# Expert results weighted per slot on ScalarE and added by the scatter into two sums per token

**Profile.** One profiled execution on the slowest core, in us unless ns is written; L12 is line 12 of the kernel. 1 busy time (PEld: TensorE's weight loads), 2 busy tenths in 40 slices (PEclk: granted clock), 3 DMA queues, 4 the chain that ended last, 5 costly groups with the idle time before them and its releaser, 6 DMA issues.

```text
span 401.7 us, 7644 instructions
## 1 busy us (share of the span) xinstructions
PE 314.3 (78%) x1951; PEld 277.9 (69%) x1951; DVE 247.5 (62%) x777; ACT 127.8 (32%) x337; POOL 238.4 (59%) x263
## 2 busy tenths in 40 slices
PE   3979930824977999999999999999999999980000
PEld 1535530514966999999999999899999999970000
DVE  2164678896588556565555555555556555543997
ACT  1312323505332343334433343343344334430000
POOL 2018599955455677777777777677777777730000
PEclk9996965555999999999999999999999999996555
DMA  8999589002122644332333333232323333316992
GB/s 282 225 241 388 171 267 431 39 1 67 53 80 69 178 146 146 119 104 95 105 100 98 97 100 106 81 104 93 106 93 104 100 98 98 102 65 217 360 382 100
DMA packets 30809, 58.35 MB, mean 145 GB/s; under 512 B 5152, under 2 KB 21792, under 8 KB 30560
## 3 DMA queue, kind: packets, MB, share of 16 engines
q1 hardware_dynamic: 21664, 33.08, 25.9%
q0 software_dynamic: 9120, 24.92, 19.4%
HBM read 41.33 MB, written 16.65 MB: 144 GB/s over the span
## 4 chain that ended last, share of the span: by engine, by line
PE 64%; DVE 19%; DMA 7%; issue 4%; POOL 3%; SPq 1%; ACT 1%; DVEq 0%; POOLq 0%; ACTq 0%
PE bank L946 15%; PE bank L934 14%; PE bank L966 9%; PE bank L968 9%; DVE x_sb L800 8%; PE bank L918 5%; DMA h_rows<-h_sb 3%; PE bank L955 2%; PE bank L956 2%; PE bank L827 2%; PE bank L815 2%; DMA h_tile<-h_rows,gather_table 2%; POOL y_rows L377 2%; POOL h_tile L371 2%; DVE tile_hot L651 1%
## 5 line engine op out<-in xcount | busy, mean ns | idle before, releaser
L377 POOL DMA_INDIRECT y_rows<-h_sb,scatter_table x95 | 94.4, 993 | 55.0 <-ACT h_sb L468 51.0
L371 POOL DMA_INDIRECT h_tile<-h_rows,gather_table x95 | 92.5, 974 | 35.3 <-issue 28.0
L934 PE MATMUL bank<-w_large_up,tileT 128*128 x380 | 94.2, 330 | 0.0
L452 ACT ACTIVATE tileT_high<-tileT 128x256 fp32r<-128x256 f32 x95 | 39.6, 417 | 126.9 <-DVE tileT L721 126.9
L946 PE MATMUL bank<-w_high,tileT_high 128*128 x190 | 79.9, 420 | 0.0
L934 PEld LDWEIGHTS bank<-w_large_up,tileT 128*128 128x128 f32 x380 | 65.2, 192 | 5.2
L713 DVE TENSOR_TENSOR tileT_low<-tileT,tileT_high 128x256 fp32r<-128x256 f32 x95 | 40.4, 426 | 45.9 <-ACT tileT_high L452 45.9
L737 DVE COPY hiddenT<-bank 96x128 f32<-96x128 f32 x95 | 27.3, 287 | 58.4 <-PE bank L956 58.2
L966 PE MATMUL bank<-w_large_down,hiddenT 96*128 x190 | 57.3, 382 | 5.7 <-DVE hiddenT L738 5.7
L366 POOL TENSOR_SCALAR row_hot<-iota_half,slot_row,token_value 128x128 f16<-128x128 f16 x48 | 40.8, 862 | 33.2 <-DVE slot_row L600 33.0
L968 PE MATMUL bank<-w_small_down,hiddenT 128*128 x190 | 56.6, 378 | 0.0
(11 more groups left out here) (131 smaller groups left out, 404.9 us busy)
## 6 DMA issues: line engine op xcount, KB each, us to landing
y_back<-y_rows SPq DMA_DIRECT2D x16, 512.0 KB, 7.1
w_large_up<-large_up SPq DMA_DIRECT2D x16, 384.0 KB, 5.4
w_small_up<-small_up SPq DMA_DIRECT2D x1, 4096.0 KB, 14.6
w_large_down<-large_down SPq DMA_DIRECT2D x1, 3072.0 KB, 20.7
xT<-x_blocks SPq DMA_DIRECT2D x4, 512.0 KB, 6.0
w_small_down<-small_down SPq DMA_DIRECT2D x16, 128.0 KB, 5.2
h_rows<-h_sb SPq DMA_DIRECT2D x16, 128.0 KB, 5.2
x_sb<-x_rows SPq DMA_DIRECT2D x16, 128.0 KB, 2.3
```

What stands on the lines that cost most here:

```text
L371: pool.indirect_dma_start(h_tile[:, t % UNROLL, :], None, h_dram[:, :], bass.IndirectOffsetOnAxis(gather_table[:, t:t + 1].bitcast(U32), 0))\
L377: pool.indirect_dma_start(y_dram[:, :], bass.IndirectOffsetOnAxis(scatter_table[:, t:t + 1].bitcast(U32), 0), y_sb[:, t % UNROLL, :], None ...
L452: nc.scalar.activation(tileT_high[:, j % 2, :, :], tileT[:, j % 2, :, :], ACT.Copy)\
L934: pe.matmul(halves[:, :, 0:INTER], tileT[:, j, c, :], w_large_up[:, bass.ds(e, 1), c, :].rearrange("p o (h i) -> p (o h) i", h=2), start=c ...
```

**Old kernel.**

- median of 3 runs: 402.77 us (399.82 to 403.2)
- profiled execution: 403.53 us, span 401.7 us
- TensorE (PE) busy: 314.3 us, 78%
- VectorE (DVE) busy: 247.5 us, 62%
- GpSimd (POOL) busy: 238.4 us, 59%
- ScalarE (ACT) busy: 127.8 us, 32%
- DMA: 58.35 MB, mean 145 GB/s
- mean granted TensorE clock: 0.886

**Reference program.**

```
h = x @ W.T + scale * ((x @ A[idx].T) @ B[idx].T)        # per block of 128 tokens
p = softmax(h @ gate_w.T);  sel = top_k(sigmoid(logits), 4);  w = p[sel] / sum(p[sel])
large = sum_e  w_e * (silu(h @ Wg[e]) * (h @ Wu[e])) @ Wd[e]          # 32 experts, 96 wide
small = sum_c  w_c * (silu(h @ cWg[c]) * (h @ cWu[c])) @ cWd[c]       # 16 chunks, 128 wide, c = e // 2
out = x + large + 0.05 * small
```

**Change tried.** Every row of h is stored with the 32 routing weights of its token behind it (288 numbers instead of 256), so the gather of a tile brings each slot's weight. The weights are computed per group in the first stage. ScalarE's copy of a tile's result out of PSUM becomes a multiplication by that slot's weight; it reads the tile's expert into a register to find the column. The scatter adds to its target in DRAM; even tiles go to one sum and odd tiles to another, and each scatter waits for the one two tiles before it, which went to the same sum. One sum starts as a DRAM-to-DRAM copy of x, the other as zeros. The tail loads both sums in four pieces each, adds them and stores. The rings for h rows and gathered tiles grow from 4 to 8 slots, and the gathers run 5 tiles ahead instead of 4. The slot table is one quarter as wide.

```diff
+    ROW = D + EXPERTS
+    H_RING, H_AHEAD = 2 * UNROLL, UNROLL + 1
+    SUMS = 2
+    PIECES = 4
...
-    h_dram = nc.dram_tensor("h_rows", [TOKENS, D], F32).ap()
-    SPARE = 2 * UNROLL
-    y_dram = nc.dram_tensor("y_rows", [TOP_K * TOKENS + SPARE * P, D], F32).ap()
+    h_dram = nc.dram_tensor("h_rows", [TOKENS, ROW], F32).ap()
+    sum_dram = [nc.dram_tensor(f"sum{i}", [TOKENS + P, D], F32).ap() for i in range(SUMS)]
...
# SyncE
-            with sp.Fori(0, GROUPS) as g:
+            for g in range(GROUPS):
                 for j in range(UNROLL):
-                    b = g * UNROLL + j
-                    load_weights(b)
-                    store_h(b, j)
+                    load_weights(g * UNROLL + j)
+                for j in range(UNROLL):
+                    store_h(g * UNROLL + j)      # also waits for weights_put of its group
             sp.dma_start(w_small_up[:, :, :, :], small_up).then_inc(small_up_loaded, 16)
+            sp.dma_start(sum_dram[0][0:TOKENS, :], x_rows).then_inc(sums_cleared, 16)
+            sp.wait_ge(zero_rows_made, 1)
+            for b in range(BLOCKS):
+                sp.dma_start(sum_dram[1][b * P:(b + 1) * P, :], zero_rows[:, :]).then_inc(sums_cleared, 16)
+            for n in range(SUMS):
+                sp.dma_start(sum_dram[n][TOKENS:, :], zero_rows[:, :]).then_inc(sums_cleared, 16)
...
+            for n in range(PIECES):
+                for i in range(SUMS):
+                    sp.dma_start(back[i][:, n * RUN:(n + 1) * RUN], rows[i][:, n * RUN:(n + 1) * RUN])\
+                        .then_inc(pieces_loaded[n], 16)
+            for n in range(PIECES):
+                sp.wait_ge(out_ready, n + 1)
+                sp.dma_start(out_rows[:, n * RUN:(n + 1) * RUN], sum_back0[:, n * RUN:(n + 1) * RUN])\
+                    .then_inc(out_stored, 16)
# GpSimd
             def scatter(t):
                 pool.indirect_dma_start(
-                    y_dram[:, :], bass.IndirectOffsetOnAxis(scatter_table[:, t:t + 1].bitcast(U32), 0),
-                    y_sb[:, t % UNROLL, :], None).then_inc(scattered[t % UNROLL], 16)
+                    sum_dram[t % SUMS][:, :], bass.IndirectOffsetOnAxis(scatter_table[:, t:t + 1].bitcast(U32), 0),
+                    y_sb[:, t % UNROLL, :], None, compute_op=ALU.add).then_inc(scattered[t % UNROLL], 16)
...
-            for t in range(UNROLL):
+            for t in range(H_AHEAD):
                 gather(t)
+            pool.wait_ge(sums_cleared, 16 * (BLOCKS + 1 + SUMS))
             for t in range(TILES):
-                if t + UNROLL < TILES:
-                    pool.wait_ge(tileT_ready, t + 1)
-                    gather(t + UNROLL)
+                if t + H_AHEAD < TILES:
+                    n = t + H_AHEAD
+                    if n >= H_RING:
+                        pool.wait_ge(tileT_ready, n - H_RING + 1)
+                        pool.wait_ge(down_copied, n - H_RING + 1)
+                    gather(n)
                 pool.wait_ge(down_copied, t + 1)
+                if t >= SUMS:
+                    pool.wait_ge(scattered[(t - SUMS) % UNROLL], 16 * ((t - SUMS) // UNROLL + 1))
                 scatter(t)
# ScalarE, per tile (unrolled instead of a loop)
+                expert = load_expert(t)
...
-                nc.scalar.activation(y_sb[:, j, :], bank[6 + j % 2][:, 0:D], ACT.Copy)\
-                    .then_inc(down_copied, 1)
+                nc.scalar.activation(y_sb[:, t % UNROLL, :], bank[6 + t % 2][:, 0:D], ACT.Copy,
+                                     scale=h_tile[:, t % H_RING, bass.ds(expert + D, 1)]).then_inc(down_copied, 1)
# VectorE, per group in the first stage (count_ranks, weigh(k) and what follows them left out of the loop)
+            def weigh(g):
+                dve.wait_ge(probs_ready, g + 1)
+                link(dve.tensor_tensor(picked[:, :, :], probs[:, :, :], chosen_rows[:, :, :], ALU.mult))
+                dve.sem_inc(probs_read, 1)
+                link(dve.tensor_reduce(sums[:, 1, :], picked[:, :, :], axis=AX_X, op=ALU.add))
+                link(dve.reciprocal(sums[:, 2, :], sums[:, 1, :]))
+                if g >= 2:
+                    dve.wait_ge(h_stored[g - 2], 16 * UNROLL)
+                half = g % 2 * UNROLL
+                dve.tensor_tensor(h_sb[:, half:half + UNROLL, D:ROW], picked[:, :, :],
+                                  over_e(sums[:, 2, :]), ALU.mult).then_inc(weights_put, 1)
# VectorE, tail
-            for b in range(BLOCKS):
-                j = b % BACK
-                dve.wait_ge(y_loaded[j], 16 * (b // BACK + 1))
-                for k in range(TOP_K):
-                    ins = dve.scalar_tensor_tensor(x_sb[:, b, :], y_back[:, j, k, :], route_weight[:, k, b:b + 1],
-                                                   x_sb[:, b, :], ALU.mult, ALU.add)
...
+            for n in range(PIECES):
+                dve.wait_ge(pieces_loaded[n], 16 * SUMS)
+                run = slice(n * RUN, (n + 1) * RUN)
+                dve.tensor_tensor(sum_back0[:, run], sum_back0[:, run], sum_back1[:, run], ALU.add)\
+                    .then_inc(out_ready, 1)
```

More of the change, by code:

```diff
@@ L26 @@
 PE_ENGINE = mybir.EngineType.PE
+ACT_ENGINE = mybir.EngineType.Activation
 AX_X = mybir.AxisListType.X
@@ L94, in moe_kernel @@
         w_small_down = sb("w_small_down", [P, CHUNKS, D])
-        BACK = CHUNKS * KC * 2 * CINTER // (TOP_K * D)
-        with nc.sbuf_tensor("y_back", [P, BACK, TOP_K, D], F32) as y_back:
+        with nc.sbuf_tensor("sum_back1", [P, BLOCKS * D], F32) as sum_back1:
             pass
@@ L125, in moe_kernel @@
             exp_neg = sb_early("exp_neg", [P, UNROLL, EXPERTS])
+            shifted = sb_early("shifted", [P, UNROLL, EXPERTS])
+            probs = sb_early("probs", [P, UNROLL, EXPERTS])
+            picked = sb_early("picked", [P, UNROLL, EXPERTS])
+            sums = sb_early("sums", [P, 3, UNROLL])
+            chosen_rows = sb_early("chosen_rows", [P, UNROLL, EXPERTS])
             score = sb_early("score", [P, UNROLL, EXPERTS + 8 - TOP_K])
@@ L144, in moe_kernel @@
             iota_half = sb_late("iota_half", [P, P], F16)
-            empty_value = sb_late("empty_value", [P, COLUMNS])
-            zeros = sb_late("zeros", [P, TOP_K * COLUMNS], F16)
+            empty_value = sb_late("empty_value", [P, 1])
+            zeros = sb_late("zeros", [P, P], F16)
             expert_key = sb_late("expert_key", [P, EXPERTS])
@@ L164, in moe_kernel @@
             pass
[L165 to L168, removed]
+        sum_back0 = sb("sum_back0", [P, BLOCKS * D])
         part_index = sb("part_index", [P, 1])
@@ L171, in moe_kernel @@
         reset_e = sb("reset_e", [P, UNROLL, EXPERTS])
[L172 to L175, removed]
         slot_row = sb("slot_row", [P, BLOCKS, TOP_K])
@@ L183, in moe_kernel @@
         gather_table = sb("gather_table", [P, COLUMNS], I32)
-        h_sb = sb("h_sb", [P, UNROLL, D])
-        y_sb = h_sb
+        with nc.sbuf_tensor("h_sb", [P, H_RING, ROW], F32) as h_sb:
+            pass
+        h_tile = sb("h_tile", [P, H_RING, ROW])
+        zero_rows = sb("zero_rows", [P, D])
         with nc.sbuf_tensor("row_hot", [P, BLOCKS, TOP_K, P], F16) as row_hot:
             pass
-        h_tile = sb("h_tile", [P, UNROLL, D])
+        y_sb = sb("y_sb", [P, UNROLL, D])
         tileT = sb("tileT", [P, 2, KC, P])
@@ L204, in moe_kernel @@
         low_by_vector = sem("low_by_vector")
-        weighed = sem("weighed")
+        zero_rows_made = sem("zero_rows_made")
+        sums_cleared = sem("sums_cleared")
+        pieces_loaded = [sem(f"pieces_loaded{n}") for n in range(PIECES)]
         high_made = sem("high_made")
@@ L216, in moe_kernel @@
         rows_copied = sem("rows_copied")
-        h_stored = [sem(f"h_stored{j}") for j in range(UNROLL)]
+        weights_put = sem("weights_put")
+        h_stored = [sem(f"h_stored{g}") for g in range(GROUPS)]
         logits_ready = sem("logits_ready")
@@ L224, in moe_kernel @@
         probs_ready = sem("probs_ready")
+        probs_read = sem("probs_read")
         chosen_ready = sem("chosen_ready")
@@ L228, in moe_kernel @@
         place_step = sem("place_step")
+        weigh_step = sem("weigh_step")
         rows_placed = sem("rows_placed")
@@ L242, in moe_kernel @@
         vector_turns = sem("vector_turns")
-        gathered = [sem(f"gathered{j}") for j in range(UNROLL)]
+        gathered = [sem(f"gathered{j}") for j in range(H_RING)]
         tileT_ready = sem("tileT_ready")
@@ L253, in moe_kernel @@
         scattered = [sem(f"scattered{j}") for j in range(UNROLL)]
-        x_rows_loaded = sem("x_rows_loaded")
-        y_loaded = [sem(f"y_loaded{j}") for j in range(BACK)]
         out_ready = sem("out_ready")
@@ L286, in _, with store_h @@
             sp.dma_start(w_large_down[:, :, :], large_down).then_inc(weights_loaded, 16)
-            def store_h(b, j):
+            def store_h(b):
                 sp.wait_ge(rows_copied, b + 1)
```

(192 more changed lines are left out.)

15 lines of the change are left out of this document (4 added, 11 removed).

**Forecast.** The prediction took TensorE to bound the loop, except where VectorE's weight work idles it, and full DMA engines the tail. Savings in tail, weight work, tables and store waits, less added VectorE work, gave 402.8 - 23.5 = 379 us, range 369 to 402.

**Outcome.** Run time went up by 4.5%.

The changed kernel takes 419.94 us (median of 4 runs, 419.31 to 421.02), the kernel before 401.6 us beside it (4 runs, 399.82 to 403.2). The ratio is 1.045 with a 95% interval of 1.041 to 1.049: slower. The forecast was 379 us, in a range of 369 to 402.

A forecast was written before the change was run, and what follows sets the result against it.

The forecast's parts named there:

- ScalarE's weighing: In the loop, weighing results on ScalarE replaces a copy there, and ScalarE is 32% busy: booked at 0.
- waits for little: In the loop, GpSimd spends 993 + 974 ns per tile on a scatter and a gather and rarely waits.
- slower case: Adding scatter reads its target first; slow issue or landing paces the loop, near 415 us; slower by over 1%: 0.18.
- second branch: In the loop, an add landing after over 6 us, only two in flight, means 3 us or more per tile.
- The tail: After the last scatter, about 10 MB shrinks to 6 MB: 22 us instead of 37.5, minus 15.5 us.
- Weight work out of the loop: VectorE's routing-weight work, which leaves TensorE idle 4.9 us between 110 and 130 us, leaves the loop: minus 5 us.
- The first stage: Before the first gather: plus 2 for VectorE operations, minus 3 for store waits, minus 2 for tables.
- added VectorE operations: In the routing stage, four small VectorE operations more per group: plus 2 us.
- fewer waits for stores: In the routing stage, eight slots for h instead of four remove much of the wait for stores: minus 3 us.
- narrower tables: Tables become a quarter as wide: minus 2 us.
- the ring: Eight slots for h rows instead of four, booked at minus 3 us for less waiting on stores.

**Why the prediction was wrong.**

**The main cause.** The adding scatter occupies GpSimd for 1.62 us where the plain one took 0.99. GpSimd issues one gather and one scatter per tile, 0.3 us apart, so its step per tile rose from 2.57 to 3.19 us, past TensorE's 2.66 us, and TensorE then waited for gathers that were issued late. With the add alone taken out, the same changed kernel took 370.0 us instead of 419.9. With 0.54 us of unrelated work put behind every scatter of the kernel before, that one went from 402.1 to 436.9 us.

**The step that failed.** The prediction's sum had no term for the new form of the scatter: of the loop's new costs it priced only ScalarE's weighing, at zero. Yet the rows said that GpSimd was the engine closest behind TensorE: 0.993 + 0.974 us, and 0.3 us before each, are 2.57 of 2.66 us per tile. In the kernel before, the chain of work that ended last even runs through GpSimd for 13 us, from gather to scatter to gather without a wait for a result, until TensorE has to wait for a gather that lands after 3.71 us (it is busy for 49.18 of 50 us between 250 and 300):

```profile
257.44 0.97 POOL h_tile L371
258.72 1.16 POOL y_rows L377
260.18 0.97 POOL h_tile L371
...
270.46 3.71 DMA h_tile<-h_rows,gather_table
```

The prediction's reading that GpSimd "waits for little" was the warning, and it was used only for the slower case. With 0.1 us to spare, a scatter that takes 0.1 us longer should be free and each further 0.1 us should cost 9.5 us over 95 tiles. With the add the step is 3.19 us, which gives (3.19 - 2.66) x 95 = 50 us, and 49.9 us is what taking it out gave back.

**The slower case was described, and given too little weight.** The prediction named, as the strongest way to a slower time, an adding scatter that takes GpSimd 1.3 to 1.5 us to issue, with a time near 415 us, and gave 0.18 to a time slower by over 1%; 1.62 us and 419.9 us were measured. The second branch of that case, a landing of over 6 us with only two scatters in flight, did not come into play: the landing rose from 2.4 to 3.9 us, under the two steps (6.4 us) that it has, and a third sum left the time at 419.5 us.

**The tail: right, a little too small.** It was forecast at 22 us instead of 37.5, counted from the first load, and took 418.0 - 398.9 = 19.1 us. The last scatter gave back 1.4 us of that, as it landed later: from its issue to the end the kernel went from 40.1 to 23.1 us, 17.0 us less where 15.5 were booked.

**Weight work out of the loop: right, a little too small.** 5 us were booked for taking VectorE's routing-weight work out of the loop. TensorE's busy time between 110 and 130 us rose from 15.07 to 18.62 us, and with the add taken out to 20.00; there the stretch from first to last scatter is 249.9 us (96.0 to 345.9) instead of 257.3 (104.3 to 361.6): 7.4 us less. What of that is owed to the gathers that run one tile further ahead was not isolated.

**The first stage: right in sign, less than half the size.** Plus 2 us for the added VectorE operations, minus 3 for fewer waits for stores and minus 2 for the narrower tables make minus 3 us; the first gather is issued 7.6 us earlier. VectorE's timeline dates it: the last group's row_hot began at 64.02 us before and at 58.65 after, 5.4 us earlier. The other 2.2 us lie between these rows and the first gather, and they are a sum: the operations on the narrower slot table take 1.9 us less there, the two operations on the routing weights that stood there are gone (1.3 us), and among the others the making of the tables' one-hot tiles and VectorE's share of w_low took 0.5 and 0.7 us longer.

```profile
64.02 1.04 DVE L607 TENSOR_SCALAR row_hot<-iota_half,slot_row,token_value 128x128 f16<-128x128 f16 x4
```

```profile
58.65 1.04 DVE L645 TENSOR_SCALAR row_hot<-iota_half,slot_row,token_value 128x128 f16<-128x128 f16 x4
```

In the kernel before, ScalarE stood still in the second group until a store of h had landed:

```profile
29.71 0.38 ACT L417 ACTIVATE h_sb<-bank 128x256 f32<-128x256 f32 x1 [4.46 <-DMA h_rows<-h_sb]
```

In the changed kernel the same instruction begins at 27.18 us and waits for TensorE alone. That the ring alone gave the 5.4 us, and not also the new order of loads and stores, was not isolated.

**ScalarE: right.** Its weighing of the results was booked at 0. The weighted copy takes 474 ns where the copy took 384, plus a register read, and GpSimd's scatters waited for it 4.7 us in all, against 51.0 us before. Without the add, the weighted copy still lets TensorE run at 50.00 of 50 us.

So every other term came out as forecast or better, and the kernel without the add takes 370 us, 9 us under the forecast; the one term that was left out turned a gain of 7.8% into a loss of 4.5%.

**What to carry to other kernels.**

Before moving work into the form of an instruction, add up the queue of the engine that issues it, with the gaps between instructions, and compare it with the step of the engine that bounds the loop: an engine that is 59% busy over the span can have 0.1 of 2.66 us to spare in the loop. If the rows hold no duration for the new form, it must enter the sum as a term with its break-even value (here 0.1 us), not as a rival. And in a list of waits, idle time before an engine's instructions that turns from another engine's name to its own "issue" gap is the sign that this engine has become the pace.

**What the runs showed of the hardware.**

**An accumulating indirect DMA costs GpSimd 1.6 times a plain one.** 128 rows of 1 KB scattered to DRAM took 0.99 us of GpSimd (median) without the add and 1.59 us with it, and landed after 2.4 and 3.9 us. GpSimd's row ends before the data has landed, so its 1.59 us is not the transfer. The Trainium skill says so in "Perfetto Trace Analysis", section "DMA Instruction — SWDGE (GPSIMD)": the reported end of such an instruction is the end of descriptor generation, not of the movement. The trace agrees, with 1.59 us against a landing at 3.9.

**It moves 96 more packets, and smaller ones.** The page's row of that queue (packets, MB, share of 16 engines), with the add, and then with it taken out:

```profile
q0 software_dynamic: 18240, 26.47, 38.9%
```

```profile
q0 software_dynamic: 9120, 26.47, 23.1%
```

95 scatters account for 9120 packets more at the same bytes, 96 each; with the add in 48 of 95 tiles the row has 13728 = 9120 + 48 x 96. The page's counts by size, again with the add and with it taken out, say which ones:

```profile
DMA packets 31248, 58.39 MB, mean 140 GB/s; under 512 B 4880, under 2 KB 23696, under 8 KB 30960
```

```profile
DMA packets 22128, 58.39 MB, mean 159 GB/s; under 512 B 4880, under 2 KB 11536, under 8 KB 21840
```

With the add there are 12160 = 95 x 128 packets more from 512 B to 2 KB and 3040 = 95 x 32 fewer from 2 to 8 KB. A scatter has 128 rows of 1 KB, so the adding one moves one packet per row, where the plain one put four rows into a packet. "Collectives: The Full Stack" in the Trainium skill, section "The bandwidth ceiling: the fold count and why AG ≠ RS ≠ AR", states that an adding transfer needs two source reads and so two read descriptors per chunk where a copy has one; its figures are for transfers between cores. The trace does not show the second read: queue bytes and the page's HBM reads (38.69 MB) are the same with and without the add. No run here shows whether GpSimd's longer time comes from the smaller packets, from more descriptors, or from something else.

**The longer gather row costs little.** With rows of 1152 bytes (288 numbers) instead of 1024 a gather took 0.99 us of GpSimd and 2.9 us to landing (0.97 and 2.8 before; medians).
